# A pre-norm transformer layer on eight cores: the projection's bias added by accumulating transfers, and the jobs of a stage dealt out to other steps

**Trace summary.** The page is one execution under the profiler, slowest core; times in us unless marked ns, Lnnn a source line. Parts: engine busy times, 40 slices in busy tenths (PEclk is TensorE's granted clock), DMA queues, the critical chain, the costliest instruction groups (busy, mean ns, idle before and its releaser), DMA issues.

```text
span 811.2 us, 17627 instructions; the slowest of 8 cores (793.0 to 811.2 us)
## 1 busy us (share of the span) xinstructions
PE 676.6 (83%) x5628; PEld 457.9 (56%) x5628; DVE 503.3 (62%) x858; ACT 375.1 (46%) x865; POOL 337.7 (42%) x477
## 2 busy tenths in 40 slices
PE   0799699898888897988899899999789897996663
PEld 0674465666656474665657575757356474673331
DVE  4304866675657578575576676767647577475552
ACT  1444255463544445444464656464444544454322
POOL 3000923252255557554480413243555358554420
PEclk9998899999999899999999999999999999998785
DMA  9998222434243242321525252624243252311321
GB/s 177 166 165 171 53 28 40 130 54 131 27 60 112 40 131 53 86 72 37 132 43 143 40 144 40 144 41 143 40 105 53 27 144 40 79 28 44 61 78 65
DMA packets 112471, 68.33 MB, mean 84 GB/s; under 512 B 99775, under 2 KB 99903, under 8 KB 112384
## 3 DMA queue, kind: packets, MB, share of 16 engines
q1 hardware_dynamic: 106656, 58.24, 31.5%
q0 software_dynamic: 5728, 8.98, 7.6%
HBM read 35.29 MB, written 16.78 MB: 64 GB/s over the span
## 4 chain that ended last, share of the span: by engine, by line
PE 51%; DVE 22%; DMA 10%; issue 9%; ACT 6%; DVEq 1%; ACTq 0%; SPq 0%
PE p_job L720 13%; PE p_job L811 13%; PE p_job L736 12%; DMA s_oT<-s_obuf 9%; DVE s_obuf L424 5%; PE p_sc L751 4%; DVE s_bs L368 3%; ACT s_pm L592 3%; DVE s_x L452 2%; PE p_o L771 2%; PE p_job L829 2%; PE p_job L837 2%; DVE s_ebuf L406 2%; DVE s_pm L414 2%; DVE s_xn L379 2%
## 5 line engine op out<-in xcount | busy, mean ns | idle before, releaser
L341 POOL TENSOR_TENSOR s_tmp<-s_vaug,s_sct 128x264 bf16<-128x264 bf16 x272 | 175.7, 680 | 266.5 <-PE p_o L802 266.5
L414 DVE TENSOR_TENSOR s_pm<-s_pm,s_mask 128x512 bf16<-128x512 bf16 (+1 forms) x256 | 143.8, 564 | 177.2 <-ACT s_pm L592 174.2
L720 PE MATMUL p_job<-s_xT,s_wqkv 128*128 128x256 bf16 x2048 | 245.2, 275 | 2.0 <-ACT s_qT L565 2.0
L720 PEld LDWEIGHTS p_job<-s_xT,s_wqkv 128*128 128x128 bf16 x2048 | 195.8, 98 | 29.3 <-issue 5.3
L592 ACT ACTIVATE s_pm<-p_sc 128x512 bf16<-128x512 f32 (+1 forms) x256 | 148.2, 581 | 113.1 <-PE p_o L771 90.0
L328 POOL TENSOR_TENSOR s_x<-s_x,s_bpb 128x256 f32<-128x256 f32 x128 | 106.4, 865 | 169.8 <-DVE s_xn L379 96.2
L811 PE MATMUL p_job<-s_wproj,s_oT 128*128 128x512 bf16 x512 | 131.7, 404 | 26.1 <-DMA s_oT<-s_obuf 25.8
L736 PE MATMUL p_job<-s_wqkv,s_xT 128*128 128x512 bf16 x512 | 135.1, 414 | 0.0
L751 PE MATMUL p_sc<-s_qZ,s_kT 128*128 128x256 bf16 x496 | 98.9, 280 | 2.2 <-ACT s_pm L592 1.9
L811 PEld LDWEIGHTS p_job<-s_wproj,s_oT 128*128 128x128 bf16 x512 | 48.0, 102 | 80.8 <-issue 40.1
L565 ACT ACTIVATE s_qT<-p_job,s_col 128x256 bf16<-128x256 f32 x128 | 53.6, 471 | 80.0 <-PE p_job L720 58.9
(11 more groups left out here) (59 smaller groups left out, 514.7 us busy)
## 6 DMA issues: line engine op xcount, KB each, us to landing
s_x<-x SPq DMA_DIRECT2D x32, 512.0 KB, 4.1
y<-s_x SPq DMA_DIRECT2D x32, 512.0 KB, 2.9
s_wqkv<-wqkv POOLq DMA_DIRECT2D x3, 2048.0 KB, 35.2
s_wproj<-wproj POOLq DMA_DIRECT2D x1, 2048.0 KB, 62.1
s_xT<-s_xn SPq DMA_TRANSPOSE x60, 3.1
s_bpb<-bproj SPq DMA_DIRECT2D x1, 512.0 KB, 10.5
s_oT<-s_obuf SPq DMA_TRANSPOSE x32, 3.1
s_win<-win POOLq DMA_DIRECT2D x1, 256.0 KB, 62.8
```

Source lines behind the costliest of these rows:

```text
L341: pool.tensor_mul(tmp[:, j * VA_W + w0:j * VA_W + w0 + 4 * SLOT], vaug[:, v0 + w0:v0 + w0 + 4 * SLOT], view(sct, (t % TPC) * 48 + j * 16 + ...
L414: dve.tensor_tensor(pm[:, p0:p0 + w], pm[:, p0:p0 + w], mask[:, 0:w], OP.min).then_inc(m_mask)
L720: t = pe.matmul(b[:, k * CH:(k + 1) * CH], wqkv[:, w:w + 128], xT[:, x0:x0 + CH], start=(k == 0 and d == 0), stop=(k == 1 and d == NDC - 1))
```

**Timings so far.**

| | before |
|---|---|
| median of 3 runs | 813.36 us |
| the profiled execution's own time | 812.76 us |
| its span on the slowest core | 811.2 us |
| TensorE (PE) busy | 676.6 us, 83% |
| VectorE (DVE) busy | 503.3 us, 62% |
| ScalarE (ACT) busy | 375.1 us, 46% |
| GpSimd (POOL) busy | 337.7 us, 42% |
| TensorE's granted clock, mean of the core | 0.934 |
| chain of waits: PE, DVE, DMA, issue, ACT | 51%, 22%, 10%, 9%, 6% |

**Reference program.**

```python
def layer(x):                              # x: 16 x 2048 x 1024, f32
    a = layernorm(x)
    q, k, v = split_heads(a @ W_qkv + b_qkv, 16)          # 16 heads of 64
    s = q @ k.T * 64 ** -0.5
    s = where(fenwick_mask, s, -inf)       # sparse below the diagonal
    o = softmax(s) @ v
    x = x + (merge_heads(o) @ W_proj + b_proj)
    a = layernorm(x)
    h = relu((a @ Win + bin)[..., None] * W1 + b1)        # 64 units, 16 inner each
    return x + (einsum(h, W2) + b2) @ Wout + bout
```

**Patch.** GpSimd's four additions for each tile become one DMA, issued on GpSimd's queue, that reads the bias tile from SBUF and accumulates into the tile of x. The semaphore for it becomes one for each buffer of x. On all engines jobs go to other steps: the second tile's projection from steps 4 and 5 to 5 and 6, the first k group to step 4, the far products of the next chunk's first tile from steps 6, 7 and 9 to 4, 5 and 6, those of its second tile from 11, 12 and 13 to 11, 12 and 12 (ahead of the layer norm and of `resid1` in VectorE's order), `far_scores` of the first tile from 10 to 11, the third v group from 14 to 12, `w_in` from 11 to 12, the first tile's projection from 12 and 13 to 13 and 14. The list of jobs follows.

```diff
             def add_bias(c, i):
                 pool.wait_ge(m_n1, 2 * c + i + 1)
-                for g in range(4):
-                    xq = x_half(TPC * c + i, g // 2)[:, (g % 2) * 256:(g % 2) * 256 + 256]
-                    pool.tensor_add(xq, xq, bpb[:, g * 256:(g + 1) * 256]).then_inc(m_xb)
+                pool.dma_start(x_tile(c, i), bpb[:, :], accum_op=OP.add).then_inc(m_xb[c % XR][i], 16)
...
                 if g == 0:
-                    dve.wait_ge(m_xb, 4 * t + 4)
+                    dve.wait_ge(m_xb[c % XR][i], 16 * (c // XR + 1))
...
# vector
-                    if s in (4, 5) and prev:
-                        resid1(TPC * n - 1, s - 4)
-                    if s == 7 and prev:
+                    if s in (4, 5, 6) and nxt:
+                        far_qk(TPC * (n + 1), s - 4)
+                    if s in (5, 6) and prev:
+                        resid1(TPC * n - 1, s - 5)
+                    if s == 8 and prev:
                         ln2_norm(TPC * n - 1)
-                    if s in (6, 7, 9) and nxt:
-                        far_qk(TPC * (n + 1), (6, 7, 9).index(s))
-                    if s in (8, 9) and ahead:
-                        ln1_stats(n + 2, s - 8)
+                    if s in (7, 9) and ahead:
+                        ln1_stats(n + 2, (7, 9).index(s))
...
                     if s == 11 and nxt:
                         pad_q(TPC * (n + 1))
-                    if s in (11, 12) and nxt:
-                        far_qk(TPC * (n + 1) + 1, s - 11)
-                    if s == 12 and ahead:
-                        for i in range(TPC):
-                            ln1_norm(n + 2, i)
-                    if s in (12, 13) and steps:
-                        resid1(TPC * n, s - 12)
-                    if s == 13 and nxt:
+                        far_qk(TPC * (n + 1) + 1, 0)
+                    if s == 12 and nxt:
+                        far_qk(TPC * (n + 1) + 1, 1)
                         far_qk(TPC * (n + 1) + 1, 2)
+                    if s in (12, 13) and ahead:
+                        ln1_norm(n + 2, s - 12)
+                    if s in (13, 14) and steps:
+                        resid1(TPC * n, s - 13)
...
# tensor
-                    if s in (4, 5) and prev:
-                        proj(TPC * n - 1, s - 4)
+                    if s in (5, 6) and prev:
+                        proj(TPC * n - 1, s - 5)
...
-                    if s in (6, 7, 8, 9) and nxt and n:
-                        k(n + 1, s - 6)
+                    if s in (4, 7, 8, 9) and nxt and n:
+                        k(n + 1, (4, 7, 8, 9).index(s))
                     if s == 10:
+                        if nxt and n:
+                            v(n + 1, 0)
+                        if steps:
+                            pv(S - 2)
+                    if s == 11:
...
-                        if nxt and n:
-                            v(n + 1, 0)
                         if nxt:
                             far_scores(TPC * (n + 1))
-                        if steps:
-                            pv(S - 2)
-                    if s == 11:
+                            if n:
+                                v(n + 1, 1)
+                    if s == 12:
+                        if nxt and n:
+                            v(n + 1, 2)
...
                             w_in(n - 1)
-                        if nxt and n:
-                            v(n + 1, 1)
-                    if s in (12, 13) and steps:
-                        proj(TPC * n, s - 12)
                     if s == 14 and nxt:
                         far_scores(TPC * (n + 1) + 1)
-                        if n:
-                            v(n + 1, 2)
+                    if s in (13, 14) and steps:
+                        proj(TPC * n, s - 13)
```

More of the change, by code:

```diff
@@ L68, in pool_jobs @@
         order = [("Q", a, 0), ("WO", z, 0), ("WO", z, 1), ("Q", a, 1), ("Q", a, 2), ("WO", z, 2), ("Q", a, 3),
-                 ("WO", z, 3), ("PJ", b, 2), ("PJ", b, 3), ("K", a, 0), ("K", a, 1), ("K", a, 2), ("K", a, 3),
-                 ("BP", n, 0), ("BP", n, 1), ("V", a, 0), ("WI", b, 0), ("V", a, 1), ("PJ", n, 0), ("PJ", n, 1),
-                 ("V", a, 2), ("W2", b, 0), ("V", a, 3)]
+                 ("WO", z, 3), ("K", a, 0), ("PJ", b, 2), ("PJ", b, 3), ("K", a, 1), ("K", a, 2), ("K", a, 3),
+                 ("V", a, 0), ("BP", n, 0), ("BP", n, 1), ("V", a, 1), ("V", a, 2), ("WI", b, 0), ("PJ", n, 0),
+                 ("PJ", n, 1), ("W2", b, 0), ("V", a, 3)]
         jobs += [j for j in order if (j[1] == 0 if j[0] == "BP" else 0 <= j[1] < NIDX)
@@ L165, in build_program @@
         m_dy = [[sem(f"y_out{k}{i}") for i in range(TPC)] for k in range(XR)]
+        m_xb = [[sem(f"x_bias{k}{i}") for i in range(TPC)] for k in range(XR)]
         m_x1t, m_x2t = [sem(f"xT_in{i}") for i in range(TPC)], [sem(f"xT2_in{i}") for i in range(TPC)]
@@ L185, in build_program @@
         m_r1, m_r2 = sem("resid1"), sem("resid2")
-        m_xb, m_fv = sem("x_bias"), sem("far_values")
+        m_fv = sem("far_values")
         nc.const_aps.register(F32, -8.0, cst[:, 0:1])
@@ L505, in _ @@
                         resid2(n - 2, s)
-                    if s in (4, 5) and prev:
-                        resid1(TPC * n - 1, s - 4)
-                    if s == 7 and prev:
-                        ln2_norm(TPC * n - 1)
-                    if s in (6, 7, 9) and nxt:
-                        far_qk(TPC * (n + 1), (6, 7, 9).index(s))
-                    if s in (8, 9) and ahead:
-                        ln1_stats(n + 2, s - 8)
-                    if s == 10 and n == 0:
+                    if s in (4, 5, 6) and nxt:
[3 more added lines that the diff above has]
+                    if s == 8 and prev:
+                        ln2_norm(TPC * n - 1)
+                    if s in (7, 9) and ahead:
+                        ln1_stats(n + 2, (7, 9).index(s))
+                    if s == 11 and n == 0:
                         dve.wait_ge(m_sm, 16)
@@ L651, in _ @@
                         q_copy(n + 1, s)
-                    if s == 6 and prev:
+                    if s == 7 and prev:
                         ln2_rstd(TPC * n - 1)
-                    if s in (6, 7, 8, 9) and nxt and n:
-                        k_copy(n + 1, s - 6)
+                    if s in (4, 7, 8, 9) and nxt and n:
+                        k_copy(n + 1, (4, 7, 8, 9).index(s))
                     if s == 10:
+                        if ahead:
+                            ln1_rstd(n + 2)
                         if nxt and n:
                             v_copy(n + 1, 0)
-                        if ahead:
-                            ln1_rstd(n + 2)
-                    if s == 11:
-                        if nxt:
-                            far_exp(TPC * (n + 1))
+                    if s == 11 and nxt:
+                        far_exp(TPC * (n + 1))
+                        if n:
+                            v_copy(n + 1, 1)
+                    if s == 12:
+                        if nxt and n:
+                            v_copy(n + 1, 2)
                         if prev:
                             s_copy(n - 1)
-                        if nxt and n:
-                            v_copy(n + 1, 1)
-                    if s in (12, 13) and prev:
-                        for ic in range(4 * s - 48, 4 * s - 44):
+                    if s == 14 and nxt:
+                        far_exp(TPC * (n + 1) + 1)
+                    if s in (13, 14) and prev:
+                        for ic in range(4 * s - 52, 4 * s - 48):
                             hidden(n - 1, ic)
-                    if s == 14 and nxt and n:
-                        v_copy(n + 1, 2)
                     if s == 15:
-                        if nxt:
-                            far_exp(TPC * (n + 1) + 1)
                         if steps:
```

**After the run.** The edit cost 2.5% of the run time.

The changed kernel took 839.5 us (median of 4 runs, 832.5 to 854.68) beside 814.25 us for the kernel before. Two of the four runs were disturbed on some of the cores; without these the ratio is 1.0247, with a 95% interval of 1.0158 to 1.0335: slower by some 2.5%. The profiled execution took 833.63 us; its span on the slowest core was 832.1 us, at a mean granted clock of 0.916 (0.934 before).

The account below looks back on a forecast made before the run. The prediction took TensorE, busy 83% of the span, to bound the main loop. Its gains, 29 + 11 + 14 + 9 = 63 us, less a third, left about 41 us: 772 us, between 752 and 796.

Parts of the forecast that it names:

- The far products in step 12, so that the 29.3 us of waiting go: Far scores on TensorE: VectorE's third product, made two steps before it is read, ends 8 waits, 29.3 us in all.
- The clock wins some 11 us: V group after each far-score wait: no longer at 1.2 GHz, it saves 1.4 us, 8 times, some 11 us.
- The projection's wait for the transposed output falls by 14 of 25.8 us: Projection on TensorE: a k or v group of 1.9 us now stands between, so 14 us are counted.
- 9 us off the waits for the normalization: TensorE's waits of 21.3 and 8.3 us: VectorE reaches the normalization one product (0.7 us) sooner, 13 times: 9 us.
- A third of the sum of 63 us, some 22 us, taken off for VectorE's load in steps 12 and 13, late bias transfers and shared DMA engines: Discount on the summed gains: VectorE slightly over pace, biases landing later, 512 KB transfers beside transposes; about 41 us left.
- The strongest way to the slower side: the transfers hold up the output's transposes, 830 us: Output's transposes, twice a stage: 32 accumulating transfers delay them over 2 us beyond their slot, giving 830 us; slower, chance 0.07.

**Why the prediction was wrong.**

The prediction was 772 us, between 752 and 796, and faster by over 1% with a chance of 0.86; the kernel became 2.5% slower.

**The main cause: the accumulating transfers were issued at the same moment as the transposes of the next chunk's normalized x, shared the DMA engines with them, and the first q group of each stage waited for these transposes: 89.6 us in 14 waits, where the kernel before had none.** With GpSimd's additions put back in the new order, the wait was 0.7 us and the kernel took 732.5 us (808.8 us for the kernel before, run beside it). With the transfers kept and only held back until these transposes had landed it took 742.5 us. With the transfers alone in the old order it took 868.7 us, 7.3% more than before. With plain transfers in place of the accumulating ones, which leaves out the sum, the wait was 38.7 us and the one run took 775.5 us: the traffic makes a good part of the cost, and the accumulation the rest. The accounts agree to 5 us: from the kernel with the new order alone to the changed one the wait grew by 88.9 us and the q and k groups' own time by 16.5 (261.7 - 245.2; after 11 of the 14 waits the first group ran wholly or partly at the low clock, 1.2 GHz), 105.4 us together; the span grew by 832.1 - 732.1 = 100.0 us.

The Trainium skill's page "DMA: Bandwidth & Descriptors", section "Issuing engines are not separate DMA queues", says that transfers started by GpSimd and by SyncE run on the same 16 DMA engines and interleave. The traces here agree: the transposes, issued by SyncE, landed in 3.2 us (median) before and in 7.6 us with GpSimd's transfers among them.

Point by point:

- *The far products in step 12, so that the 29.3 us of waiting go*: right. This wait has no line in the changed kernel's trace.
- *The clock wins some 11 us*: right in kind, too small. With the new order alone TensorE's busy time fell from 676.6 to 646.3 us, by 30.3 us, as the mean granted clock went from 0.934 to 0.971. The estimate counted only the v group after each far-score wait.
- *The projection's wait for the transposed output falls by 14 of 25.8 us*: it fell to 5.2 us with the new order alone, by 20.6. The projection begins a step later; in the stage from 262 to 296 us of that kernel it began 4.9 and 6.2 us after its two transposes had been issued, more than the 3.1 us that they take.
- *9 us off the waits for the normalization*: they went from 29.6 to 27.1 us with the new order alone. The product with v of the second tile waits for the same normalization, and this took the place of the far scores' wait.
- *A third of the sum of 63 us, some 22 us, taken off for VectorE's load in steps 12 and 13, late bias transfers and shared DMA engines*: **this is the step that failed.** For the order of jobs nothing had to be taken off: the kernel with it alone gained 79.1 us of span (811.2 to 732.1), of which the waits named (29.3, 20.6 and 2.5 us) and the busy time (30.3) make up 82.7. And for the transfers it was far too little. They were priced by their late landing and a general sharing of the engines; the sum has no term for what each norm releases at the same moment. That is a transpose of 3.2 us which the q group of the next stage needs, and behind the second norm, in step 13, there are only two to three steps until then. The price of the transfers was 100 us (832.1 less 732.1), and in the old order of jobs, where the second norm comes a step sooner, 55.9 us (867.1 less 811.2).
- *The strongest way to the slower side: the transfers hold up the output's transposes, 830 us*: the kind of mechanism was right, but the transposes were others. Those of the output landed in 3.1 us (median, 5.0 at most) as before, as they are issued at other times than the transfers. That the time came so near (the profiled execution took 833.63 us) is luck: the order of jobs gained 79 us and not 41, and the transfers cost 100 us and not the 58 between 772 and 830. It was given a chance of 0.07.

GpSimd was not on the chain, so taking 106.4 us of additions from it could win nothing directly; they were moved to DMA engines that were, with DMA at 10% of the chain before and 20% after. With the transfers held back the kernel was still 10 us slower than with the additions left on GpSimd (742.5 and 732.5 us).

**What to carry to other kernels.**

A transfer that replaces an engine's work is put into the DMA engines at the moment when its semaphore comes; ask what else the same event releases, and whether a late landing of that one stops the engine that bounds the kernel. When a transfer has slack (this one had over a stage) hold it back behind the one that has none: here a wait on the transposes' semaphores made 742.5 us out of 833.6. Ask also whether the engine's work had to move at all: left on an engine off the chain, the additions gave 732.5 us. And when a change has two parts, price them apart: the order of jobs alone was worth 9.3%, and the other part took more than that away. The price of one part can hang on the other: the transfers cost 55.9 us in the old order and 100 in the new.

**What the runs showed of the hardware.**

- DMA transposes of a 128 x 1024 bf16 tile suffered far more from transfers within SBUF than the bytes moved suggest. In the kernel before, two by themselves took 21 ns a packet; in one of the changed kernel's slow stages, beside two accumulating transfers of 512 KB, packets took 59 ns. Transposes took up to 18.6 us to land instead of 3.1 to 4.1, and in that stage the engines together moved as little as 49 GB/s.
- The packets of an accumulating transfer within SBUF took about twice as long as those of a plain one. The 32 transfers have 4608 packets, 10336 on GpSimd's queue less the 5728 of the kernel before. Over the whole span they took (20.2% of 16 x 832.1 us, less 7.6% of 16 x 811.2 us for the weights) / 4608 = 370 ns each, those of plain transfers put in the same place (15.0% of 16 x 773.9 us, less the same) / 4608 = 189 ns. Both ran beside the transposes. The transfers landed in 8.5 and 5.5 us (medians); held back until these transposes had landed, the accumulating ones took 6.8. That the reading and adding at the destination is what fills the engines is argued from these two, not shown by itself.
- One long wait costs more than its length: after 11.28 us without work TensorE ran at a granted clock of 0.50, 1.2 GHz, and the next q group took 3.57 us where 1.91 is usual.
